# Mixture-of-experts and attention layer on eight cores: expert rows brought in by a transposing transfer

**Profile.** How to read it: one execution, slowest core, us unless ns; L and a number is a source line. 1 busy time by engine, 2 the same in 40 slices (tenths; PEclk the granted TensorE clock), 3 DMA queues, 4 the chain that set the end, 5 groups by cost and what they waited for, 6 DMA issues and landing times.

```text
span 2424.8 us, 38517 instructions; the slowest of 8 cores (2377.9 to 2424.8 us)
## 1 busy us (share of the span) xinstructions
PE 2271.4 (94%) x12121; PEld 1067.6 (44%) x12121; DVE 705.3 (29%) x1092; ACT 544.3 (22%) x873; POOL 470.1 (19%) x501
## 2 busy tenths in 40 slices
PE   5999999989799999999988889989998999989998
PEld 2444444434345444545444434444443444434443
DVE  6444444632121111111211111211223423233331
ACT  4444443332122221212111101111112102021120
POOL 0000000702122222222221222222212111111210
PEclk9999999999899999999999999999998999999999
DMA  9144421586997989696598989898347792763927
GB/s 231 33 124 121 124 48 36 173 146 130 188 205 160 187 184 194 149 181 168 106 197 178 200 190 229 180 204 188 96 106 172 152 199 79 146 136 77 201 57 148
DMA packets 140368, 365.27 MB, mean 151 GB/s; under 512 B 48544, under 2 KB 48928, under 8 KB 130080
## 3 DMA queue, kind: packets, MB, share of 16 engines
q0 software_dynamic: 65312, 218.28, 51.7%
q1 hardware_dynamic: 74880, 144.52, 17.8%
HBM read 1534.41 MB, written 78.12 MB: 665 GB/s over the span
## 4 chain that ended last, share of the span: by engine, by line
PE 75%; DMA 20%; issue 1%; DVE 1%; SPq 1%; POOL 0%; ACT 0%; DVEq 0%; POOLq 0%; ACTq 0%
PE bank L681 18%; PE bank L824 18%; PE bank L707 17%; PE bank L763 8%; DMA wp<-wg,tidx 7%; PE bank L800 6%; PE bank L775 4%; DMA yl<-y_scr 4%; DMA out<-zx 3%; DMA xl<-x_slots 3%; PE bank L692 2%; DMA zx<-xr 2%; DMA x_st<-xf 2%; PE bank L645 1%; PE bank L609 1%
## 5 line engine op out<-in xcount | busy, mean ns | idle before, releaser
L681 PE MATMUL bank<-wp,xTs 128*128 x2496 | 601.9, 388 | 47.0 <-DMA wp<-wg,tidx 46.7
L707 PE MATMUL bank<-wp,hT 128*128 x2496 | 562.2, 381 | 9.0 <-DMA wp<-wg,tidx 7.7
L514 POOL DMA_INDIRECT wp<-wg,tidx x312 | 308.5, 989 | 997.5 <-PE bank L681 470.1
L824 PE MATMUL bank<-xT,wqk 128*128 128x512 bf16 x2048 | 456.6, 382 | 8.9 <-ACT xT L866 7.9
L929 ACT ACTIVATE hs<-bank 128x512 bf16<-128x512 f32 x312 | 186.2, 597 | 871.8 <-PE bank L681 867.0
L681 PEld LDWEIGHTS bank<-wp,xTs 128*128 128x128 bf16 x2496 | 238.9, 100 | 301.5 <-issue 75.3
L707 PEld LDWEIGHTS bank<-wp,hT 128*128 128x128 bf16 x2496 | 240.6, 98 | 280.5 <-issue 16.5
L824 PEld LDWEIGHTS bank<-xT,wqk 128*128 128x128 bf16 x2048 | 197.0, 98 | 253.8 <-issue 28.9
L1144 DVE COPY hT<-bank 128x512 bf16<-128x512 bf16 x312 | 132.3, 425 | 527.1 <-PE bank L692 527.1
L763 PE MATMUL bank<-wv_s,xT 128*128 128x512 bf16 x1024 | 248.9, 387 | 0.0
L907 ACT ACTIVATE qk<-bank,bqk 128x512 bf16<-128x512 f32 x256 | 175.7, 687 | 280.6 <-PE bank L824 278.1
(11 more groups left out here) (149 smaller groups left out, 727.7 us busy)
## 6 DMA issues: line engine op xcount, KB each, us to landing
y_scr<-ys SPq DMA_DIRECT2D x156, 256.0 KB, 14.1
wo_s<-wo_p POOLq DMA_DIRECT2D x64, 512.0 KB, 9.8
yl<-y_scr SPq DMA_DIRECT2D x78, 256.0 KB, 15.2
wqk<-wqk_p POOLq DMA_DIRECT2D x7, 2048.0 KB, 16.2
x_slots<-xl SPq DMA_DIRECT2D x3, 3328.0 KB, 14.8
xl<-x_slots SPq DMA_DIRECT2D x39, 256.0 KB, 14.9
xT_scr<-xTs SPq DMA_DIRECT2D x39, 256.0 KB, 15.3
xTs<-xT_scr SPq DMA_DIRECT2D x39, 256.0 KB, 9.1
```

Source lines behind the costliest of these rows:

```text
L514: e.indirect_dma_start(out=wp[k][:, b:b + 8192], out_offset=None, in_=wg[:, :], in_offset=bass.IndirectOffsetOnAxis(ap=tidx[:, c:c + 1], a ...
L681: m = e.matmul(hb[q % 2][:], xTs[i % 4][:, dc * 128:(dc + 1) * 128], weights(c // 2, vs[x], n), start=(dc == 0), stop=(dc == 7))
L707: m = e.matmul(yk[2 * x + nh][:], hT[x][:, c * 512 + f * 128:c * 512 + (f + 1) * 128], weights(2 + c // 2, vs[x], n), start=(c == 0 and f ...
L824: i = e.matmul(pj[k % 2][:], wqk[pan % 2][:, b * 1024 + din * 128:b * 1024 + (din + 1) * 128], xT[:, din * 2048 + g * 512:din * 2048 + (g ...
```

**Timings so far.**

| what | us |
|---|---|
| time, median of 3 runs | 2437.21 (2427.35 to 2460.32) |
| time of the profiled execution | 2426.42 |
| its span on the slowest core (core 4) | 2424.8 |
| spans of the eight cores | 2377.9 to 2424.8 |
| PE busy on that core | 2271.4 (94%) |
| ScalarE busy (ACT) | 544.3 (22%) |
| VectorE busy (DVE) | 705.3 (29%) |

**Reference program.**

```python
def layer(x):                                   # x: 2 x 8192 x 1024, float32
    xn = layernorm(x)
    s = attn(xn)                                # per token, softmax over 4 heads; Wq, Wk, Wv: 1024 x 4096; Wo: 4096 x 1024
    g = silu(ffn(xn))
    return x + s * g

def ffn(x):                                     # E = 8 experts, DFF = 4096, top 2 of 8
    probs = softmax(x @ Wr.T)
    vals, idx = top_k(probs, 2)
    gate = one_hot(idx) weighted by vals / vals.sum(-1)
    h = silu(einsum('btd,efd->btef', x, W1))
    y = einsum('btef,edf->bted', h, W2)
    return einsum('bte,bted->btd', gate, y)
```

**Change tried.** The rows of a tile are loaded from `x_slots` by a transposing transfer straight into `xTs`, in the first pass and again in the second. TensorE's transposes, ScalarE's evictions, `xT_scr` with its stores and reloads, and the buffers `xl` are gone. A load for step i waits until the hidden matmuls of the pair that used the buffer before are done. To make room, `xTs` and the output reload buffers `yl` (and `sco`, `zero`) trade places in SBUF, and SyncE waits for the routing tables before its first load.

```diff
-        xTs = []                       # at RA + 65536, four of 1024 bf16
+        yl = []                        # at RA + 65536, two of 1024 f32 (sco at the same place)
...
-        xl = []                        # at RD, two of 1024 bf16
-        zero = xl[1]
+        zero, o = at(RD + 2048, "zero", 1024, BF16)
+        xTs = []
+        for i in range(4):
+            t_, o = at(o, f"xTs{i}", 1024, BF16)
+            xTs.append(t_)
...
                 def load_slots(i):
                     t = i % NT
-                    if i >= 2:
-                        e.wait_ge(s_xtp, 32 + i - 1)
-                    e.dma_start(out=xl[i % 2],
-                                in_=x_slots[t * 128:(t + 1) * 128, :]).then_inc(s_xl[i % 2], 16)
-                def store_xTs(i):
-                    e.wait_ge(s_xte, 32 + i + 1)
-                    e.dma_start(out=xT_scr[i * 128:(i + 1) * 128, :],
-                                in_=xTs[i % 4]).then_inc(s_xst[i % 4], 16)
-                def reload_xTs(i):
...
+                    if i >= 4:
+                        e.wait_ge(s_hm, 8 * ((i - 4) // 2 + 1))
+                    e.dma_start_transpose(out=xTs[i % 4].rearrange("p (c t) -> p c t", c=8),
+                                          in_=x_slots[t * 128:(t + 1) * 128, :]
+                                          ).then_inc(s_xl[i % 4], 16)
...
+                e.wait_ge(s_tab, 3)
                 e.wait_ge(s_disp, 512)
                 load_slots(0)
                 load_slots(1)
                 load_slots(2)
                 load_slots(3)
-                store_xTs(0)
-                store_xTs(1)
                 for i in range(NSTEP):
-                    if i + 4 < NT:
+                    if i + 4 < NSTEP:
                         load_slots(i + 4)
                     store_y(i)
-                    if i + 2 < NT:
-                        store_xTs(i + 2)
-                    if NT <= i + 4 < NSTEP:
-                        reload_xTs(i + 4)
                     if NT <= i + 2 < NSTEP:
                         reload_y(i + 2)
...
                 def hidden(t, q, vs):
-                    if c == 0 and i < NT:
-                        e.wait_ge(s_xte, 32 + i + 1)
-                    elif c == 0:
-                        first = NT + (i - NT) % 4
-                        e.wait_ge(s_xrl[i % 4], 16 * ((i - first) // 4 + 1))
+                    if c == 0:
+                        e.wait_ge(s_xl[i % 4], 16 * (i // 4 + 1))
...
-                    if 2 * t + 2 < NT:
-                        slot_transposes(2 * t + 2)
                     outputs(t, 2, vs)
                     outputs(t, 3, vs)
-                    if 2 * t + 3 < NT:
-                        slot_transposes(2 * t + 3)
...
-                    for i in (2 * t + 2, 2 * t + 3):
-                        if i < NT:
-                            evict_xTs(i)
```

More of the change, by code:

```diff
@@ L46, in build_program @@
     x_slots = nc.dram_tensor("x_slots", [NSLOT, D], BF16, kind="Internal").ap()
-    xT_scr = nc.dram_tensor("xT_scr", [NT * 128, D], BF16, kind="Internal").ap()
     y_scr = [nc.dram_tensor(f"y_scr{i}", [NSLOT, 512], F32, kind="Internal").ap() for i in range(2)]
@@ L197, in build_program @@
         o = RA + 65536
-        xTs = []
-        for i in range(4):
-            t_, o = at(o, f"xTs{i}", 1024, BF16)
-            xTs.append(t_)
+        oo = o
+        yl = []
+        for i in range(2):
+            t_, o = at(o, f"yl{i}", 1024, F32)
+            yl.append(t_)
+        sco = []
+        for g in range(4):
+            t_, oo = at(oo, f"sco{g}", 512, F32)
+            sco.append(t_)
         hs = []
@@ L215, in build_program @@
         ys.append(at(RD + 14336, "ys3", 512, F32)[0])
-        o = RD
-        xl = []
-        for i in range(2):
-            t_, o = at(o, f"xl{i}", 1024, BF16)
-            xl.append(t_)
-        zero = xl[1]
[L222 to L226, removed]
+        zero, o = at(RD + 2048, "zero", 1024, BF16)
[3 more added lines that the diff above has]
+            xTs.append(t_)
         assert o <= RD + 12288
[L228 to L231, removed]
         wv_s = []
@@ L312, in build_program @@
         s_disp = sem("rows_dispatched")
-        s_xl = [sem(f"slot_rows_landed{i}") for i in range(2)]
+        s_xl = [sem(f"slot_rows_landed{i}") for i in range(4)]
         s_wp = [sem(f"weight_piece_landed{i}") for i in range(4)]
-        s_xst = [sem(f"xTs_stored{i}") for i in range(4)]
-        s_xrl = [sem(f"xTs_reloaded{i}") for i in range(4)]
         s_hm = sem("h_mm")
@@ L611, in transpose8 @@
                     i.then_inc(s_xtp, 1)
[L613 to L617, removed]
                 def logits(r):
@@ L844, in _ @@
                 score_sums(NU - 1)
-                slot_transposes(0)
-                slot_transposes(1)
                 e.wait_ge(s_tab, 3)
@@ L873, in evict_xTr @@
                     e.copy(xTr[r % 2], xtp).then_inc(s_xte, 1)
[L875 to L879, removed]
                 def inverse_std(n):
@@ L920, in _ @@
                 e.wait_ge(s_sel, NU)
-                evict_xTs(0)
-                evict_xTs(1)
                 for t in range(NPAIR):
```

**Estimate beforehand.** TensorE was taken to bound the kernel between 540 and 1800 us, the DMA engines close behind. Of 37 us leaving its path about half, 18 us, was kept, with a little DMA room gained: 2420 us expected, within 2385 to 2560.

**After the run.** Slower: a run takes 12.1% more time than it did.

The changed kernel takes 1.1208 times as long as before, with a 95% interval of 1.1033 to 1.1384; its profiled execution took 2750.62 us, where 2420 us were predicted within 2385 to 2560. The cores now differ more, 2520.7 to 2749.1 us against 2377.9 to 2424.8.

What follows compares the result with a forecast made beforehand.

Steps and rivals of the forecast that it cites:

- What binds the kernel: Between 540 and 1800 us TensorE was said to bound the kernel, DMA engines close behind, busy for 0.87 and 0.85.
- four buffers hide the loads' own latency: Tile loads in the experts: four buffers let a load start a pair ahead, so its latency should be hidden.
- What leaves TensorE's path: TensorE's 312 slot transposes, 24.5 us, and their waits, 11.4 and 1.2 us: 37 us in all, about half kept, 18 us.
- The step that failed: DMA side: 117 plain transfers removed cost 92 us; 78 transposing loads at about the plain price take 61 us.
- The strongest other side: Each transposing load goes in 1024 pieces at 92 ns, 5.9 us; all 78 cost 460 us, kernel about 2610 us.
- The chance of 0.30 for slower: Whole kernel: chance 0.30 of being slower by over 2%, against 0.58 within 2% and 0.12 faster by over 2%.

**Why the prediction was wrong.**

**The main cause.** A transposing transfer that meets the weight transfers makes the packets of both wait, so weights land late and TensorE waits for them: 295.4 us between 540 and 2150 us, where it waited 54.4 us before the change. The kernel took 1.1208 times as long. The waiting is in few packets: 234 of the 9088 weight packets of 16 KB took over 4 us, up to 25 us, and none before. Three runs show the cause, and a fourth speaks against its main rival. With the same loads made plain, everything else as changed, the kernel took 0.9892 times the time before (0.9778 to 1.0005), so the loss lies in the transposing loads and not in the rest of the change. With the loads transposing in the first pass only, it took 2586.51 us against 2439.77 for the kernel before, with 121 GB/s in that pass and 180 GB/s in the other, and all its weight packets over 4 us came before 1300 us, the last transposing load being issued at 1290. With the loads transposing but the weights left out, it took 2335.02 us, and the hardware queue's packets took 483 us instead of 891. With the outputs' stores and reloads taken off SyncE's queue, where they stand behind the transposing loads, TensorE still waited 205.4 us for weights.

**What binds the kernel.** The prediction said that TensorE binds the experts and the DMA engines stand close behind. That was right: in the profile before, the engines are busy for 0.87 and 0.85 of two stretches of 500 us in the experts. That this small room made the loss so large is argued; no run varied it but the one that leaves the weights out. It also said that four buffers hide the loads' own latency, and that held: TensorE waits 9.7 us for rows.

**What leaves TensorE's path.** The prediction took 37 us off the path for TensorE's 312 transposes and their waits, and kept half, 18 us, because TensorE would only reach its waits for weights sooner. The kernel with plain loads bears this out as far as it can be resolved: about 1.1% faster with an interval that touches 1, and waits for weights that rose from 54.4 to 69.8 us. The changed kernel lacks the same transposes, and its loss buries the gain.

**The step that failed** is "if a transposing one costs about the same" as a plain transfer of 256 KB, 0.78 us of all engines, so that the engines gain a little room. In the experts the 256-byte packets belong to the tile loads alone, and their time, waiting included, shared by 16 engines, gives the price of a load. Cut into 1024 plain pieces beside the weights, the 78 loads took 92.8 us, 1.2 us each. Transposing without the weights they took 116.8 us, 1.5 us each. Transposing beside the weights they took 482.4 us, 6.2 us each, most of it in few packets that stood still. The whole hardware queue, which also carries the output stores and reloads, went from 422 us with plain rows (17.4% of 2424.7) to 444, 483 and 891 us in the same order. So the greater part of the cost is of the meeting, and the prediction priced each transfer as if it were alone. The Trainium skill (Advanced Engine Details and Errata, section X-Bar Transpose (TRN2)) says that transposing transfers on this chip are as fast as regular ones; the run without weights roughly agrees, 483 us for the queue against 444 for plain pieces (these, however, beside the weights), and the run with them does not, 891 us. The page DMA: Bandwidth & Descriptors of the Trainium skill (section Rules for kernel authors) says that a transpose next to ordinary transfers "needs nothing"; it says so where it rules which transfers must be kept apart for right results, and read of time the measurement decides against it.

**The strongest other side**, by which a transposing load goes in 1024 pieces at 92 ns each and the kernel takes about 2610 us, came nearest, and came there by luck. It was right about the number of pieces. Its 92 ns was the mean of a queue whose packets are mostly larger; a 256-byte piece takes 18.6 ns in the mean as a plain transfer, and the kernel with such pieces took 1.0051 times the time before. That the pieces of the changed kernel have a mean of 97 ns comes from a few long halts, of which this side knew nothing; its 460 us for all loads meet the measured 482 for another reason. The chance of 0.30 for slower was too small, and the range, 2385 to 2560 us, ended below even this side's own time.

**Where the time lies.** The experts' hidden matmuls end at 2140 us instead of 1800. Of these 340 us, 241 are more waiting for weights; 29 more waiting for VectorE's evictions of the hidden rows (11.5 to 40.8 us), which may stand behind outputs whose transfers are late (VectorE's waits for the reloads rose from 87.2 to 149.5 us, for the stores from 9.4 to 54.4); about 38 are waits that the profile names "issue"; some 37 us come from the matmuls themselves, whose busy time rose from 601.9 and 562.2 to 618.1 and 583.4 us. In 600 to 1100 us the granted clock fell from 0.97 to 0.86 of full speed, where TensorE was busy for 357.13 us instead of 465.97; that the clock lengthened these matmuls is argued. About 25 us of transposes and 13 us of their waits went, and 10 us of waiting for rows came. That sums to about 318 us; some 22 us are not assigned. The rows of the matmuls and of the wait for VectorE, before and then after:

```profile
L681 PE MATMUL bank<-wp,xTs 128*128 x2496 | 601.9, 388 | 47.0 <-DMA wp<-wg,tidx 46.7
L707 PE MATMUL bank<-wp,hT 128*128 x2496 | 562.2, 381 | 9.0 <-DMA wp<-wg,tidx 7.7
PE bank L692 <- DVE hT L1144: 11.5, 2, 7.7
```

```profile
L646 PE MATMUL bank<-wp,xTs 128*128 x2496 | 618.1, 395 | 121.9 <-DMA wp<-wg,tidx 78.9
L672 PE MATMUL bank<-wp,hT 128*128 x2496 | 583.4, 393 | 217.6 <-DMA wp<-wg,tidx 216.5
PE bank L657 <- DVE hT L1092: 40.8, 6, 19.9
```

**What stays open** is what a halted packet waits for: that the engines wait for one another, or for one place that all write through, was not told apart. Only the weights were tried as the other traffic. Nor was it settled how much of the loss passes through SyncE's queue; the run with the outputs moved to ScalarE lost some three quarters as much, but TensorE then waited 88.0 us for ScalarE, against 0.6. About 39 us, an eighth of the loss, is what the small pieces cost as plain transfers. And the same program lost from 96 us on one core (core 4) to 330 on another (core 0), with 111 and 185 weight packets over 4 us; why these halts are more on one core is not known.

**What to carry to other kernels.**

Where a stage runs close to the limit of its DMA engines, do not price a transposing transfer by its bytes or its pieces: ask what it does to the other transfers in flight, and look for a stretch in which it meets few; here the same loads cost 6.2 us of all engines each beside the weights and 1.5 us without them. A transpose on TensorE costs a visible but small time (here about 25 us for 312), and a plain reload in the second pass costs less than transposing again beside a stream of weights (2586.51 against 2750.62 us). When a queue's share of the engines rises while its bytes fall, and two queues together pass a share of 1, read it as waiting, and look at single packets: the median can be unchanged while a few stand still.

**What the runs showed of the hardware.**

- Plain packets of 256 bytes add little packet time here: 79872 of them, in place of 9984 of 2 KB, added 22 us to the time of a queue's packets on 16 engines. The kernel with them still took some 39 us longer, as the loads came later.
- Transposing loads beside the weights halt few packets for long: on the slowest core 234 of 9088 weight packets took over 4 us (longest 24985 ns), where none did before the change, and the median was 1227 ns against 1438.
- The issue of a transposing load is itself long and depends on the traffic: a median of 1240 ns without the weights, 3518 ns with them and up to 50504 ns, during which SyncE's queue issues nothing else. A plain load at the same place took 383 ns. Cut into 1024 plain pieces, a load took 407 ns in the median but up to 47911 ns, so single long issues are not proper to transposing.

The loads of the tile in the kernel with plain loads, and then in the changed one (duration of the issue in ns, minimum, median, maximum):

```profile
L368 SPq DMA_DIRECT2D xTs<-x_slots x78: 319/383/1460, 477.1 to 1740.4; - x78
```

```profile
L368 SPq DMA_TRANSPOSE xTs<-x_slots x78: 1222/3518/50504, 477.8 to 2095.8; - x78
```
